# Routed experts of a gated layer: the token slots become the stationary operand, 512 weight columns move, and the gated rows are transposed for the way down

**Trace summary.** How to read it: one execution, slowest core, us unless ns; L and a number is a source line. 1 busy time by engine, 2 the same in 40 slices (tenths; PEclk the granted TensorE clock), 3 DMA queues, 4 the chain that set the end, 5 groups by cost and what they waited for, 6 DMA issues and landing times.

```text
span 553.4 us, 12175 instructions
## 1 busy us (share of the span) xinstructions
PE 468.7 (85%) x4843; PEld 318.0 (57%) x4851; DVE 398.1 (72%) x1017; ACT 210.1 (38%) x439; POOL 57.8 (10%) x88
## 2 busy tenths in 40 slices
PE   6989777789979889899996889788636799999996
PEld 3555443347922239697543444455435667699995
DVE  0469997798859996555558998999999748224474
ACT  1126812345594425314543343334123452334420
POOL 0010022104006000120000000011000330100012
PEclk9999999989989999999999899999787999999998
DMA  7999000000030000004000000000000440000001
GB/s 246 431 414 197 4 1 2 0 1 2 2 115 1 0 2 1 1 2 153 1 2 0 3 1 1 3 3 2 1 3 1 156 153 1 1 1 0 3 1 43
DMA packets 5783, 27.07 MB, mean 49 GB/s; under 512 B 864, under 2 KB 3552, under 8 KB 4832
## 3 DMA queue, kind: packets, MB, share of 16 engines
q1 hardware_dynamic: 5728, 26.30, 13.5%
HBM read 25.71 MB, written 0.59 MB: 48 GB/s over the span
## 4 chain that ended last, share of the span: by engine, by line
PE 44%; DVE 36%; issue 8%; ACT 5%; DMA 2%; POOL 1%; SPq 1%; DVEq 1%; ACTq 0%; POOLq 0%
PE ps L642 6%; PE ps L1022 5%; PE ps L627 5%; DVE regA L1849 5%; DVE lower L1926 5%; DVE k L1924 4%; PE ps L765 4%; PE ps L667 4%; PE ps L766 3%; PE ps L1034 2%; DVE regA L1829 2%; DMA regA<-in_patches 2%; DVE HA L1461 2%; PE ps L987 2%; PE ps L899 2%
## 5 line engine op out<-in xcount | busy, mean ns | idle before, releaser
L1849 DVE SCALAR_TENSOR_TENSOR regA<-ps,regW 128x384 f32<-128x384 f32 x96 | 49.0, 553 | 15.6 <-ACT regW L1216 14.8
L765 PE MATMUL ps<-regW 128*128 128x384 f32 x96 | 43.0, 530 | 15.5 <-DVE regA L1849 13.1
L1216 ACT ACTIVATE regW<-ps 128x384 f32<-128x384 f32 x48 | 23.6, 491 | 72.9 <-PE ps L766 72.9
L1829 DVE COPY_PREDICATED regA<-ball,ps 128x768 f32<-128x768 int32 x45 | 40.6, 1039 | 4.5 <-ACT ball L1195 4.5
L766 PE MATMUL ps<-regW 128*128 128x384 f32 x96 | 39.2, 491 | 0.0
L2071 DVE TENSOR_TENSOR regA<-ps,regA 128x512 f32<-128x512 f32 x16 | 11.1, 691 | 34.2 <-ACT regA L1346 34.2
L1419 POOL TENSOR_TENSOR rstd<-rstd,mhalf 128x1 f32<-128x1 f32 x36 | 20.6, 571 | 118.3 <-DVE rstd L1761 94.4
L707 PE MATMUL ps<-ohs,regA 128*128 128x384 bf16 x96 | 25.8, 353 | 7.6 <-DVE regA L1829 1.2
L1926 DVE TENSOR_TENSOR lower<-lower,k 128x30 f32<-128x30 f32 (+14 forms) x90 | 29.8, 331 | 3.1
L765 PEld LDWEIGHTS ps<-regW 128*128 128x128 f32 x96 | 15.0, 191 | 29.5 <-DVE regA L1849 21.7
L667 PE MATMUL ps<-ball,regW 128*128 x256 | 30.8, 279 | 1.1 <-DVE ball L1834 0.6
(11 more groups left out here) (312 smaller groups left out, 937.2 us busy)
## 6 DMA issues: line engine op xcount, KB each, us to landing
regW<-in_w SPq DMA_DIRECT2D x3, 2048.0 KB, 7.8
regW<-in_wd SPq DMA_DIRECT2D x1, 4096.0 KB, 18.8
regW<-in_wu SPq DMA_DIRECT2D x1, 4096.0 KB, 28.7
regA<-in_tab SPq DMA_DIRECT2D x2, 1024.0 KB, 18.4
regW<-in_qkw SPq DMA_DIRECT2D x1, 1544.0 KB, 6.5
regA<-in_patches SPq DMA_DIRECT2D x1, 1296.0 KB, 10.8
regA<-in_patches SPq DMA_DIRECT2D x1, 972.0 KB, 12.2
cst<-in_consts SPq DMA_DIRECT2D x1, 878.0 KB, 9.3
```

Source lines behind the costliest of these rows:

```text
L765: nc.tensor.matmul(unit_at(n, 0, 384), w[:, HD + 1:TURNS], x, start=True, stop=True)
L1829: post(nc.vector.copy_predicated(dst, m.unsqueeze(1).to_broadcast([128, 2, 384]), src), "tab_used")
L1849: ins = nc.vector.scalar_tensor_tensor(featT[:, r % 6, low, :, 0 if side else 33:32 if side else 65], unit_at(n, 1, 384).rearrange("p (c t ...
```

**Timings so far.**

- time, median of 3 runs: 556.23 us (555.02 to 557.11)
- profiled execution: 555.2 us, span 553.4 us
- TensorE matmul busy (PE): 468.7 us, 85%
- TensorE weight load busy (PEld): 318.0 us, 57%
- VectorE busy (DVE): 398.1 us, 72%
- ScalarE busy (ACT): 210.1 us, 38%
- GpSimd busy (POOL): 57.8 us, 10%
- mean granted TensorE clock: 0.967 of full speed

**Computes.**

```python
def _L1_ffn_ref(x, gate_w, w1, w2, w3, sw1, sw2):
    ...
    xf = x.reshape(-1, D)
    logits = xf @ gate_w.T
    wts, idx = jax.lax.top_k(logits, K)          # K = 1
    wts = jax.nn.softmax(wts, axis=-1)
    comb = jnp.einsum('nke,nk->ne', jax.nn.one_hot(idx, E, dtype=xf.dtype), wts)
    h = jax.nn.silu(jnp.einsum('nd,eid->nei', xf, w1)) * jnp.einsum('nd,eid->nei', xf, w3)
    y = jnp.einsum('nei,edi->nd', h * comb[:, :, None], w2)
    y = y + jax.nn.gelu(xf @ sw1.T, approximate=False) @ sw2.T
    return y.reshape(x.shape)
```

**Modification.** The operands of the way up change places. GpSimd first copies each window of 128 slots to a fixed place (`own_slots`); that is the stationary operand, and two matmuls move 512 columns of `w1` and of `w3` past it. The inner values then lie along the free axis, one slot to a partition, so four TensorE transposes (`inner_rows`) and a VectorE copy from PSUM (`gT`) put them back as `down` needs them. `down(k)` is issued two windows behind `up`, and the loops of TensorE, ScalarE and VectorE are laid out again for that. GpSimd's addition of the early shared products comes behind its 16 copies.

```diff
--- before.py
+++ after.py
@@ -164,6 +164,7 @@
         gs = regA[:, 0:4 * N]
         sg = regA[:, 4608:5632].rearrange("p (u i) -> p u i", u=2)
         gg = regA[:, 5632:6656].rearrange("p (u i) -> p u i", u=2)
+        gT = regW[:, 12288:13312].rearrange("p (u i) -> p u i", u=2)
         ov1 = regW[:, 13312:16384].rearrange("p (u w i) -> p u w i", u=2, w=3)
         sh_early = regA[:, 7808:7808 + 6 * 128]
         h3T = regA[:, 6656:6656 + N]
@@ -197,7 +198,7 @@
         sems("edges_ready", "unit_ps", "unit_used", "relu_done", "signs_set", "gram_ps", "gram_used", "sums_copied", "sums_ps", "beta_ps", "beta_done",
              "xT_ps", "xT_done", "scores_ready", "solved", "e_ps", "delta_done",
              "o_ps", "o_done", "o_recip", "o_scaled", "ot_ps", "ot_done", "y_ps", "y_done", "l1_step")
-        sems("h3_ready", "h3T_ready", "gate_ps", "s1_ps", "s1_used", "sh_ps", "sh_early_ps", "sh_early_done", "sh_added", "up_ps", "silu_done", "g_done",
+        sems("h3_ready", "h3T_ready", "gate_ps", "s1_ps", "s1_used", "sh_ps", "sh_early_ps", "sh_early_done", "sh_added", "up_ps", "silu_done", "g_done", "gT_ps", "gT_done", "slots_copied",
              "y1_ps", "y1_copied", "ov_up_ready", "ov_down_ready", "h3T_ps", "top_ready", "wtop_exp")
         block = ctx.enter_context(nc.Block())
         count = {}
@@ -298,6 +299,10 @@
 
             if n > 0:
                 eng.wait_ge(S[name], n)
+
+        def own_slots(k):
+
+            return B[1 + k // 8][:, k % 8 * 128:(k % 8 + 1) * 128]
 
         def cell_place(n):
 
@@ -1009,38 +1014,47 @@
 
             def up(k):
 
-                if k % 4 == 0:
-                    starts[:] = window_starts(pe, k, 4)
+                pe.wait_ge(S["slots_copied"], k + 1)
                 if k >= 2:
                     pe.wait_ge(S["g_done"], k - 1)
                 if k >= E1:
                     pe.wait_ge(S["ov_up_ready"], k - E1 + 1)
                 for v, w in enumerate((w1, w3)):
-                    for c in range(4):
-                        o = (k % 2) * 1024 + v * 512 + c * 128
-                        wt = w[:, k * INNER + c * 128:k * INNER + (c + 1) * 128] if k < E1 else ov1[:, k % 2, v, c * 128:(c + 1) * 128]
-                        last = nc.tensor.matmul(ps[:, o:o + 128], wt, B[4][:, bass.ds(starts[k % 4], 128)], start=True, stop=True)
+                    o = (k % 2) * 1024 + v * 512
+                    wt = w[:, k * INNER:(k + 1) * INNER] if k < E1 else ov1[:, k % 2, v, :]
+                    last = nc.tensor.matmul(ps[:, o:o + 512], own_slots(k), wt, start=True, stop=True)
                 post(last, "up_ps")
 
+            def inner_rows(k):
+
+                pe.wait_ge(S["g_done"], k + 1)
+                if k >= 2:
+                    pe.wait_ge(S["gT_done"], k - 1)
+                for c in range(4):
+                    o = (6 + k % 2) * 512 + c * 128
+                    last = nc.tensor.transpose(ps[:, o:o + 128], gg[:, k % 2, c * 128:(c + 1) * 128], I)
+                post(last, "gT_ps")
+
             def down(k):
 
-                pe.wait_ge(S["g_done"], k + 1)
+                pe.wait_ge(S["gT_done"], k + 1)
                 if k >= 2:
                     pe.wait_ge(S["y1_copied"], k - 1)
                 if k >= E1:
                     pe.wait_ge(S["ov_down_ready"], k - E1 + 1)
                 for c in range(4):
                     wt = w2[:, k * INNER + c * 128:k * INNER + (c + 1) * 128] if k < E1 else ov1[:, k % 2, 2, c * 128:(c + 1) * 128]
-                    last = nc.tensor.matmul(ps[:, 2048 + (k % 2) * 512:2176 + (k % 2) * 512], wt, gg[:, k % 2, c * 128:(c + 1) * 128],
+                    last = nc.tensor.matmul(ps[:, 2048 + (k % 2) * 512:2176 + (k % 2) * 512], wt, gT[:, k % 2, c * 128:(c + 1) * 128],
                                             start=(c == 0), stop=(c == 3))
                 post(last, "y1_ps")
 
-            starts = []
-            up(0)
-            for k in range(1, E1 + NOV):
-                up(k)
-                down(k - 1)
-            down(E1 + NOV - 1)
+            for k in range(E1 + NOV + 2):
+                if k < E1 + NOV:
+                    up(k)
+                if k >= 2:
+                    down(k - 2)
+                if 1 <= k <= E1 + NOV:
+                    inner_rows(k - 1)
             pe.wait_ge(S["y1_copied"], E1 + NOV)
             columns_to_rows(1)
             for t in range(6, NT):
@@ -1361,13 +1375,13 @@
                     places[:] = late_weights(act, 0, NOV, (E1 - 1) * INNER)
                 post(nc.scalar.activation(ov1[:, k % 2, 2, :], w2[:, bass.ds(places[k - E1], INNER)], ACT.Copy), "ov_down_ready")
 
-            silu(0)
-            for k in range(1, E1 + NOV):
-                silu(k)
-                result(k - 1)
-                if E1 <= k + 1 < E1 + NOV:
-                    late_down(k + 1)
-            result(E1 + NOV - 1)
+            for k in range(E1 + NOV + 2):
+                if k < E1 + NOV:
+                    silu(k)
+                if k >= 2:
+                    result(k - 2)
+                if E1 <= k < E1 + NOV:
+                    late_down(k)
             rows_out(1)
 
             act.wait_ge(S["top_ready"], 1)
@@ -1432,8 +1446,12 @@
                     nc.gpsimd.tensor_tensor(HA[:, b, :], HA[:, b, :], R["l1_b"], ALU.add).then_inc(S["hb_ready"], 1)
                 tile_inv_sqrt(NORM[b, k], b)
             if stop > 4:
+                pool.wait_ge(S["sorted_ready"], 2)
+                for k in range(E1 + NOV):
+                    if k % 4 == 0:
+                        at = window_starts(pool, k, 4)
+                    nc.gpsimd.tensor_copy(own_slots(k), B[4][:, bass.ds(at[k % 4], 128)]).then_inc(S["slots_copied"], 1)
                 pool.wait_ge(S["sh_early_done"], 2)
-                pool.wait_ge(S["perm_used"], 2 * NT)
                 post(nc.gpsimd.tensor_tensor(HB[:, 0:6, :], HB[:, 0:6, :], sh_early.rearrange("p (t d) -> p t d", d=128), ALU.add),
                      "sh_added")
                 unsort(3 * NT)
@@ -2058,18 +2076,23 @@
             route(E1, 1, 1, INNER)
             dve.wait_ge(S["in_ffn2"], 48)
             places = late_weights(dve, 0, NOV, (E1 - 1) * INNER)
-            for k in range(E1 + NOV):
-                if E1 <= k + 1 < E1 + NOV:
-
-                    dve.wait_ge(S["up_ps"], k)
+            for k in range(E1 + NOV + 1):
+                if k < E1 + NOV:
+                    dve.wait_ge(S["silu_done"], k + 1)
+                    if k >= 2:
+                        dve.wait_ge(S["gT_ps"], k - 1)
+                    post(nc.vector.tensor_tensor(gg[:, k % 2, :], ps[:, (k % 2) * 1024 + 512:(k % 2) * 1024 + 1024], sg[:, k % 2, :],
+                                                 ALU.mult), "g_done")
+                if k:
+                    dve.wait_ge(S["gT_ps"], k)
+                    if k >= 3:
+                        dve.wait_ge(S["y1_ps"], k - 2)
+                    post(nc.vector.tensor_copy(gT[:, (k - 1) % 2, :], bank(6 + (k - 1) % 2)), "gT_done")
+                if E1 <= k + 2 < E1 + NOV:
+                    dve.wait_ge(S["up_ps"], k + 1)
                     for v, w in enumerate((w1, w3)):
-                        last = nc.vector.tensor_copy(ov1[:, (k + 1) % 2, v, :], w[:, bass.ds(places[k + 1 - E1], INNER)])
+                        last = nc.vector.tensor_copy(ov1[:, k % 2, v, :], w[:, bass.ds(places[k + 2 - E1], INNER)])
                     post(last, "ov_up_ready")
-                dve.wait_ge(S["silu_done"], k + 1)
-                if k >= 2:
-                    dve.wait_ge(S["y1_ps"], k - 1)
-                post(nc.vector.tensor_tensor(gg[:, k % 2, :], ps[:, (k % 2) * 1024 + 512:(k % 2) * 1024 + 1024], sg[:, k % 2, :],
-                                             ALU.mult), "g_done")
             make_unperm(1)
             dve.wait_ge(S["wtop_exp"], 1)
             step(nc.vector.reciprocal(scl[:], wtop[:]))
```

**Outcome.** Slower: a run takes 1.4% more time than it did.

The changed kernel took 563.21 us (median of 4 runs, 562.52 to 564.29) beside 556.40 us before (median of 4 runs, 555.02 to 557.11). The two medians lie 6.8 us apart, or 1.22%. The ratio on record for these runs is 1.0136, with a 95% interval of 1.0114 to 1.0157; of 556.40 us that is 7.6 us, between 6.3 and 8.7.

The account below looks back on a forecast made before the run. TensorE was taken to bound the window loop without a gap. Way up -1.1, transposes +7.4, start +0.6 and drain +1.0 sum to +7.9 us, so about 564 us, range 561 to 567.5 us.

Parts of the forecast that it names:

- Transposes: On TensorE in the window loop: 64 added transposes at about 0.115 us each, 0.46 us a window, 7.4 us in all.
- The way up: On TensorE in the window loop: 4 passes of 512 columns make a window 1.72 us instead of 1.79, saving 1.1 us.
- Weight loads: On TensorE in the window loop: three quarters of them go, saving nothing, since they were hidden behind the streaming.
- The rival: On TensorE: weight loads pace the 128-column passes, so another 13.8 us is saved, 550 us; chance of any faster result 0.05.
- VectorE's copies: Inside the window loop: the new copies cost nothing, with ScalarE at 0.60 and VectorE at 0.69 us a window.
- The start behind GpSimd: Before the loop: the first way up now waits for GpSimd's first copy, by estimate 0.6 us.
- The drain: At the loop's end: the last window also waits for transposes and a 0.7 us copy, 1 us net.

**Why the prediction was right.**

It forecast 564 us as the likeliest time, within 561 to 567.5, and slower with a chance of 0.89; 563.21 us was measured, with the medians 6.8 us apart. **The main cause is the 64 transposes on TensorE, which already bounded the loop without a gap.** Without them, with untransposed rows copied by VectorE instead, the changed kernel took 555.64 us, level with the 555.37 us of the kernel before (ratio 1.0007, 0.9992 to 1.0022). The transposes put alone into the kernel before, their results written to banks that nobody reads, made it 562.40 us beside the same 555.37 (ratio 1.0128, 1.0112 to 1.0143).

Term by term, predicted and traced:

- Transposes: forecast 0.46 us a window and 7.4 us in all, from nine transposes elsewhere that took 1.20 us. Traced: 0.44 us a window, 7.0 us. The records of these transposes last 273 ns each, 9.6 us in all, but they start about 0.11 us apart, and spacing is what a full engine pays.
- The way up: forecast 1.72 us instead of 1.79, 1.1 us saved. Traced: 1.72. Four passes of 512 columns stream as many columns as 16 of 128.
- Weight loads: forecast that leaving out three quarters of those of the way up saves nothing, because they hide behind the columns. They went from 98% busy in the loop to 65%, and the loop got longer. The rival, that loads set the pace of the short passes and the time would be 550 us, is refuted by the 1.72 us.
- VectorE's copies: forecast to cost nothing inside the loop. VectorE went from 17.6 to 28.6 us busy there, and in the steady loop TensorE's chain has no wait for it. The forecast's reading of the load was too small, though: it took 0.60 us for ScalarE and 0.69 us for VectorE as a window's work, which is one instruction of each. Over the loop before, ScalarE was busy 19.42 us and VectorE 17.63 us, or 1.21 and 1.10 us a window. VectorE's 28.62 us after the change are 1.79 us of a window of 3.05, so the conclusion held all the same.
- The start behind GpSimd, whose first copy the first way up waits for: forecast 0.6 us, an estimate without a row behind it; traced 0.36.
- The drain, the last windows' work at the end of the loop: forecast 1.0 us net. The loop grew by 7.29 us, and 7.0 - 1.1 = 5.9 of that is steady work, so about 1.4 us is drain: two waits of 0.79 us where there had been one of 0.52, and pipeline fills. Moving only the last window's transposes ahead took 1.49 us off the loop in the trace (51.22 to 49.73 us), so most of this term is the order of work at the end. Side by side the times went from 562.64 to 561.74 us, with intervals that overlap, so there the gain shows only in the trace.

The sum forecast was +7.9 us. The trace has 7.65 us, and the recorded ratio 7.6 us with an interval of 6.3 to 8.7. That the sum came so close is partly luck: the transposes and the start were taken 0.4 and 0.24 us too high, the drain 0.4 us too low. The mechanism does not hang on that, since the transposes are 7.0 of the 7.65 us.

The Trainium skill, "TensorE: Matmul & The Clock Gate", Part 4 (PE-mode transpose), gives about 275 ns for a 128x128 bf16 transpose inside a kernel. The 273 ns of a float32 record here agree, as a latency; taken as the cost, 64 of them would be 17.5 us, more than twice the 7.0 us that the loop paid. The Trainium skill, on the same page under "The mechanism", says in one sentence that weight loads overlap matmuls in flight only when they go to other rows of the array, and in another that a load into a background weight buffer can be pulled ahead as well. This trace does not agree with the "only", and the second sentence leaves room for what it shows: loads of 0.19 us, to all 128 rows, lie inside a row of four passes that take 1.72 us, the time of their columns at the rate of the 384-column passes (1.29 us for four). From the timelines of the two engines, one way up and a load in it:

```profile
496.69 1.88 PE L1025 MATMUL ps<-regW,ball 128*128 128x512 f32 x4
...
497.12 0.19 PEld L1025 LDWEIGHTS ps<-regW,ball 128*128 128x128 f32 x1 [0.24 <-issue]
```

**What to carry to other kernels.**

Where an engine's chain in a loop has no gap, count what the change puts on that engine, by the spacing of such instructions in a run (group time over count), not by the duration of one record. With the streamed columns unchanged, a quarter of the instructions and of the weight loads bought only 0.07 of 1.79 us a window here; an operand order that needs a transpose afterwards has to save more of the full engine's time than the transposes add, 0.44 us a window here. If a loop is spread over more steps, look at its last two rounds separately: here the last window's transposes, which had waited in the order of the steady state, fitted into the wait ahead of them.

**What the runs showed of the hardware.**

- A float32 transpose of 128 columns shows as one record and cost 0.11 us in the stream (four in 0.44 us), half of a float32 matmul of the same columns, which shows as two records (eight matmuls in 1.79 us, 0.22 each).
- A TensorE whose weight loads are busy 98% of a stretch can still be paced by its columns. Before the change the loads were busy for 43.02 of 43.93 us; with three quarters of the way up's loads gone (33.41 of 51.22 us) the way up was only 0.07 us a window shorter.
